# A decoder layer on one core: the next batch's cross-attention projections spread over head steps 0 to 3

## The diff under test

Before, all fifteen projection matmuls of the next batch are issued in step 0. After, steps 0 and 1 issue three each (keys and values of the first and the second 128 rows), step 2 six (the queries) and step 3 three (keys and values of the last 64 rows). ScalarE's second split moves from step 3 to 4, VectorE's from 4 to 5; the key transposes from 5 to 6 and their copies from 5 and 6 to 6 and 7; the query transposes and their copy from 7 to 8. In the tail, TensorE's two parts move from steps 7 and 9 to 8 and 10, ScalarE's from 8 to 9 and VectorE's from 10 to 11. No instruction is added or removed.

```diff
--- before.py
+++ after.py
@@ -644,21 +644,21 @@
 
     def dve_front(self, dve, b, par, j):
         k = self.k
-        if j in (3, 4):
-            dve.wait_ge(self.hi_ready.sem, self.hi_ready.value(b, j - 2))
+        if j in (3, 5):
+            dve.wait_ge(self.hi_ready.sem, self.hi_ready.value(b, (j - 1) // 2))
             for c in (0, 1) if j == 3 else (2,):
                 n = P if c < 2 else self.KEYS - 2 * P
                 kv = (self.Y[:, c * 256:(c + 1) * 256] if c < 2 else self.X[:, 0:256])[0:n]
                 kh = lambda lo: kv[:, lo:lo + P].rearrange("p (h d) -> p h d", h=self.HEADS)
                 last = dve.scalar_tensor_tensor(self.KS[0:n, c, :, 16:24], kh(0), 1 / WS, self.KS[0:n, c, :, 0:8],
                                                 ALU.mult, ALU.subtract)
-            if j == 4:
+            if j == 5:
                 for s in range(2):
                     q = self.X[:, 256 + s * P:256 + (s + 1) * P].rearrange("p (h d) -> p h d", h=self.HEADS)
                     last = dve.scalar_tensor_tensor(self.QS[:, par, s, :, 8:16], q, self.D ** -0.5 / WS,
                                                     self.QS[:, par, s, :, 0:8], ALU.mult, ALU.subtract)
             last.then_inc(self.lo_ready.sem, 1)
-        if j == 7:
+        if j == 8:
             dve.wait_ge(self.QT_ps.sem, self.QT_ps.value(b, 1))
             dve.tensor_copy(self.QT[:, par, :, :].rearrange("p g q -> p (g q)"), self.X.bitcast(F16))\
                 .then_inc(self.QT_ready.sem, 1)
@@ -676,27 +676,29 @@
 
     def pe_front(self, pe, b, par, j):
         k = self.k
+        def project(out, cols, whi, wlo, first):
+            n = cols.stop - cols.start
+            for i, (a, w) in enumerate(((self.XThi, whi), (self.XTlo, whi), (self.XThi, wlo))):
+                last = pe.matmul(out[0:n], a[:, cols], w, start=(first and i == 0), stop=(i == 2),
+                                 skip_group_check=True)
+            return last
+
         if j == 0:
             pe.wait_ge(self.XTlo_ready.sem, self.XTlo_ready.value(b, 1))
             pe.wait_ge(self.x_done.sem, self.x_done.value(b, -1))
-
-            def project(out, cols, whi, wlo, first):
-                n = cols.stop - cols.start
-                for i, (a, w) in enumerate(((self.XThi, whi), (self.XTlo, whi), (self.XThi, wlo))):
-                    last = pe.matmul(out[0:n], a[:, cols], w, start=(first and i == 0), stop=(i == 2),
-                                     skip_group_check=True)
-                return last
-
-            for c in range(2):
-                last = project(self.Y[:, c * 256:(c + 1) * 256], slice(c * P, (c + 1) * P),
-                               k.Wkv_hi[:, :], k.Wkv_lo[:, :], c == 0)
-            last.then_inc(self.kv01_ready.sem, 1)
+        if j in (0, 1):
+            last = project(self.Y[:, j * 256:(j + 1) * 256], slice(j * P, (j + 1) * P),
+                           k.Wkv_hi[:, :], k.Wkv_lo[:, :], j == 0)
+            if j == 1:
+                last.then_inc(self.kv01_ready.sem, 1)
+        if j == 2:
             for s in range(2):
                 project(self.X[:, 256 + s * P:256 + (s + 1) * P],
                         slice(self.MEM + s * P, self.MEM + (s + 1) * P), k.Wq_hi[:, :], k.Wq_lo[:, :], s == 0)
+        if j == 3:
             project(self.X[:, 0:256], slice(2 * P, self.KEYS), k.Wkv_hi[:, :], k.Wkv_lo[:, :], False)\
                 .then_inc(self.kvq_ready.sem, 1)
-        if j == 5:
+        if j == 6:
             pe.wait_ge(self.lo_ready.sem, self.lo_ready.value(b, 2))
             for half, bank in enumerate((self.Y, self.X)):
                 for u in (2 * half, 2 * half + 1):
@@ -722,7 +724,7 @@
 
     def act_front(self, act, b, par, j, first=False):
         k = self.k
-        if j in (2, 3):
+        if j in (2, 4):
             ready = self.kv01_ready if j == 2 else self.kvq_ready
             act.wait_ge(ready.sem, ready.value(b, 1))
             if j == 2 and not first:
@@ -734,14 +736,14 @@
                 act.activation(self.KS[0:n, c, :, 0:16].rearrange("p h (t d) -> p h t d", t=2), bc(kh(0), 2, 2),
                                ACT.Copy, scale=1 / WS)
                 last = act.activation(self.V32[0:n, par, c, :, 0:8], kh(P), ACT.Copy, scale=1 / WS)
-            if j == 3:
+            if j == 4:
                 for s in range(2):
                     q = self.X[:, 256 + s * P:256 + (s + 1) * P].rearrange("p (h d) -> p h d", h=self.HEADS)
                     act.activation(self.QS[:, par, s, :, 0:8], q, ACT.Copy, scale=self.D ** -0.5 / WS)
                     last = act.activation(self.QS[:, par, s, :, 16:24], q, ACT.Copy, scale=self.D ** -0.5 / WS)
             last.then_inc(self.hi_ready.sem, 1)
-        if j in (5, 6):
-            half = j - 5
+        if j in (6, 7):
+            half = j - 6
             act.wait_ge(self.KT_ps.sem, self.KT_ps.value(b, half + 1))
             act.copy(self.KT[:, par, 2 * half:2 * half + 2, :].rearrange("p g q -> p (g q)"),
                      (self.Y, self.X)[half].bitcast(F16)[:, 0:6 * P]).then_inc(self.KT_ready.sem, 1)
@@ -956,8 +958,8 @@
                     nb, npar, nh = self.head(b, par, h + 2)
                     self.pe_shift(pe, nb, npar, nh // 4)
                 self.pe_front(pe, b + 1, 1 - par, h)
-                if h in (7, 9):
-                    self.tail(b, pe=pe, j=(h - 7) // 2)
+                if h in (8, 10):
+                    self.tail(b, pe=pe, j=(h - 8) // 2)
                 if h % 4 == 0:
                     self.pe_values(pe, *self.unit(b, par, h // 4 - 1))
                 if h == 2:
@@ -1026,7 +1028,7 @@
                 self.dve_front(dve, b + 1, 1 - par, h)
                 if h == 3:
                     self.dve_output(dve, tail_st, b - 1, 1)
-                if h == 10:
+                if h == 11:
                     self.tail(b, dve=dve, j=1)
                 if h == 11:
                     self.dve_output(dve, tail_st, b, 0)
@@ -1073,7 +1075,7 @@
                     self.act_output(act, b - 1, 1)
                 if h == 9:
                     self.act_output(act, b, 0)
-                if h == 8:
+                if h == 9:
                     self.tail(b, act=act, j=0)
                 self.act_front(act, b + 1, 1 - par, h)
                 self.act_early(act, b + 2, h)
```

## What the kernel has to compute

```python
def _L0_xattn_ref(x, mem, Wq, Wkv, Wout, bout):
    HEADS = 16
    b, n, dim = x.shape                      # 16, 256, 128
    h = HEADS
    d = dim // h                             # 8
    scale = d ** (-0.5)
    mem_len = mem.shape[1]                   # 64
    q = x @ Wq
    xc = jnp.concatenate((mem, x), axis=1)
    kv = xc @ Wkv
    k, v = jnp.split(kv, 2, axis=-1)
    q, k, v = (to_heads(q), to_heads(k), to_heads(v))
    dots = jnp.einsum('bhid,bhjd->bhij', q, k) * scale
    mask = j_idx > i_idx + mem_len
    dots = jnp.where(mask[None, None], -jnp.inf, dots)
    attn = jax.nn.softmax(dots, axis=-1)
    out = jnp.einsum('bhij,bhjd->bhid', attn, v)
    out = out.transpose(0, 2, 1, 3).reshape(b, n, dim)
    return out @ Wout + bout

x = x + _L0_attn_ref(_layernorm(x), ...)
x = x + _L0_xattn_ref(_layernorm(x), ctx_1024, Wq, Wkv, Wout, bout)
x = x + _L0_ffn_ref(_layernorm(x), ...)
```

## Baseline

| what | value |
|---|---|
| median of the timed runs | 1477.96 us (1474.21 to 1482.11) |
| the profiled execution: its own time | 1467.2 us |
| its span in the profile | 1465.4 us |
| mean granted TensorE clock | 0.867 of 2.4 GHz |
| busy: TensorE matmuls | 1170.2 us (80%) |
| busy: TensorE weight loads | 798.8 us (55%) |
| busy: VectorE | 944.4 us (64%) |
| busy: ScalarE | 576.8 us (39%) |
| busy: GpSimd | 320.1 us (22%) |
| first and last projection matmul (L686) | 720.0 and 1223.6 us into the span |

### Profiler output for the unedited kernel

How to read it: one execution, slowest core, us unless ns; L and a number is a source line. 1 busy time by engine, 2 the same in 40 slices (tenths; PEclk the granted TensorE clock), 3 DMA queues, 4 the chain that set the end, 5 groups by cost and what they waited for, 6 DMA issues and landing times.

```text
span 1465.4 us, 37192 instructions
## 1 busy us (share of the span) xinstructions
PE 1170.2 (80%) x13562; PEld 798.8 (55%) x13651; DVE 944.4 (64%) x3517; ACT 576.8 (39%) x1305; POOL 320.1 (22%) x422
## 2 busy tenths in 40 slices
PE   2688988888888889788688888878888888379982
PEld 1355655556666656455445555545555555268882
DVE  4577777777776768567466766676666767423333
ACT  1244444434343434234145444444444444145450
POOL 6221110111111111111200020212202021435552
PEclk9999999999999999789578968787878878589996
DMA  4000000000000008990000000000000000022225
GB/s 102 1 9 2 9 2 9 2 9 1 3 8 2 9 2 173 200 175 2 1 5 2 2 15 0 15 0 15 13 2 15 0 15 0 22 59 71 70 67 176
DMA packets 61204, 47.04 MB, mean 32 GB/s; under 512 B 6317, under 2 KB 55376, under 8 KB 60576
## 3 DMA queue, kind: packets, MB, share of 16 engines
q1 hardware_dynamic: 56496, 36.71, 12.0%
q0 software_dynamic: 4592, 8.60, 1.8%
HBM read 17.57 MB, written 28.64 MB: 32 GB/s over the span
## 4 chain that ended last, share of the span: by engine, by line
PE 57%; DVE 24%; issue 11%; DMA 3%; ACT 2%; POOL 2%; SPq 1%; another core or an unknown queue 0%; DVEq 0%; POOLq 0%; ACTq 0%
PE ps L768 4%; PE ps L1656 4%; DVE x_mneg L778 4%; PE ps L380 4%; PE ps L1579 3%; PE ps L686 3%; PE ps L849 3%; PE ps L1424 3%; PE ps L1785 3%; PE ps L1632 2%; PE ps L818 2%; PE ps L1634 2%; DMA f_xs<-sorted_rows 2%; PE ps L1637 2%; PE ps L1668 2%
## 5 line engine op out<-in xcount | busy, mean ns | idle before, releaser
L838 ACT ACTIVATE x_E<-ps 128x512 f32<-128x512 f32 x256 | 153.9, 610 | 83.8 <-PE ps L818 80.3
L777 DVE TENSOR_REDUCE x_mneg<-ps 128x1 f32<-128x192 f32 x262 | 92.7, 354 | 134.2 <-PE ps L762 133.2
L768 PE MATMUL ps<-x_QM,x_KT 32*128 32x256 f16 (+2 forms) x771 | 115.9, 261 | 33.1 <-DVE x_QM L803 13.2
L778 DVE TENSOR_REDUCE x_mneg<-ps 128x1 f32<-128x320 f32 x262 | 125.9, 481 | 0.0
L768 PE MATMUL ps<-x_KT,x_QT 24*128 24x192 f16 (+1 forms) x524 | 117.3, 308 | 5.5 <-issue 5.5
L1555 POOL TENSOR_TENSOR a_rope<-a_qraw,rope_sb 128x144 f32<-128x144 f32 x36 | 18.0, 501 | 466.5 <-ACT a_sq L1511 466.5
L1645 ACT ACTIVATE a_E<-ps 128x512 f32<-128x512 f32 x128 | 77.0, 602 | 73.0 <-PE ps L1637 73.0
L1675 ACT COPY a_OT<-ps 128x448 f32<-128x448 f32 x65 | 34.6, 532 | 174.6 <-PE ps L1656 174.6
L768 PEld LDWEIGHTS ps<-x_QM,x_KT 32*128 32x128 f16 x771 | 57.1, 99 | 77.9 <-issue 41.4
L478 POOL DMA_INDIRECT expert_rows<-f_ost,f_idu x78 | 76.7, 983 | 82.3 <-DVE f_ost L447 53.5
L1589 DVE TENSOR_REDUCE a_mneg<-ps 128x2 f32<-128x256 f32 x132 | 55.2, 418 | 52.2 <-PE ps L1579 52.2
(11 more groups left out here) (363 smaller groups left out, 2943.4 us busy)
## 6 DMA issues: line engine op xcount, KB each, us to landing
sorted_rows<-pad_row SPq DMA_DIRECT2D x8, 2080.0 KB, 28.1
f_xs<-sorted_rows SPq DMA_DIRECT2D x39, 130.0 KB
f_y<-expert_rows SPq DMA_DIRECT2D x4, 1024.0 KB
ffn_raw<-in_L_ffn_W_dram SPq DMA_DIRECT2D x8, 256.0 KB, 2.6
out_dram<-f_y SPq DMA_DIRECT2D x8, 256.0 KB, 5.4
expert_rows<-f_ost,f_idu POOLq DMA_INDIRECT x78
sorted_rows<-r_rows,r_posu POOLq DMA_INDIRECT x64
ctx_all<-in_ctx_dram SPq DMA_DIRECT2D x1, 512.0 KB, 6.2
```

Of the source, the lines that this page charges most:

```text
L768: pe.matmul(out, weights, moving, start=start, stop=False, skip_group_check=True)
L777: dve.tensor_reduce(m[:, 0:1], S[:, 0:192], AX.X, ALU.max, negate=True)
L778: dve.tensor_reduce(m[:, 1:2], S[:, 192:512], AX.X, ALU.max, negate=True)\
L838: act.activation(self.E32[:, u % 2, h % 4, :], self.t_bank(h), ACT.Exp).then_inc(self.exp_done.sem, 1)
```

## On the chip

Slower: a run takes 1.9% more time than it did.

The changed kernel takes 1507.91 us (median of ten runs) beside 1477.37 us for the kernel before: a ratio of 1.0189, with a 95% interval of 1.0139 to 1.0238. Some executions of either kernel come out slower than its others (two of the ten here took 1646.04 and 1957.14 us): the medians count them all, while the ratios leave such ones out where enough others remain, and so can differ from the quotient of two medians. The changed kernel's profiled execution took 1514.5 us, with a span of 1512.7 us, so the two profiles stand 47.3 us apart where the medians stand 30.5 us apart.

What follows compares the result with a forecast made beforehand. TensorE and VectorE were taken to alternate as the last in cross-attention. A gain of 1.1 us less 0.3 us for later transposes gives 0.8 us in each of 16 rounds, 13 us: 1465 us, range 1447 to 1480 us.

Steps and rivals of the forecast that it cites:

- TensorE and VectorE take turns, and the longest wait is at the projections: In cross-attention each engine waits for the other, longest in step 0 behind projection and value matmuls, 2.88 + 1.83 us.
- The gain of the spreading: Cross-attention, steps 0 to 3: spreading the projections, after what later steps pay back, gains 1.1 us a round.
- the win: Step 0: three of four projection parts, about 0.72 us each, leave it, so the wait there is 2.16 us shorter.
- What steps 2 and 3 pay back: The projection part in step 2 is paid in full, 0.72 us; that in step 3 is half hidden, 0.36 us.
- The pieces that follow the projections one step later: Later transposes, those of the queries now in step 8 beside 24 value matmuls: 0.3 us a round taken off the gain.
- The way to a slower kernel that the prediction named: Moved key and query transposes paid in full, 21 us, spreading returns 11 us: 1488 us; slower by over 0.5%: chance 0.09.
- The clock was taken as given: Step 0 was put at the lower clock, 1.2 GHz; full-clock stretches have less to hide and lower the sum, unsized.

## Afterwards

### Why the prediction was wrong

The kernel became 1.9% slower (1507.91 us, before 1477.37) because the key chain moved one step later in each batch: the split of the last keys and the queries into high and low parts, and above all the twelve key transposes behind it, which went from step 5 to step 6. With only this chain and the copies of the keys put back to their old steps, everything else as changed, the kernel took 1480.75 us, each of its four runs faster than every run of the changed kernel, and the cross-attention stage 521.0 instead of 552.5 us in the profiles. The key transposes late, with the split early, still cost: 1505.89 us. (A batch has sixteen head steps; the lengths of steps here are taken between row maxima on VectorE and are means over fourteen batches of one profiled execution of each kernel.)

**What the move does.** In step 5 the twelve transposes (0.84 us) used to fill a wait that TensorE has anyway, until VectorE has made the shift columns. In the changed kernel this wait is empty, 0.85 us in the batch looked at, and the transposes come behind the shift transposes and, in odd batches, beside the router's logits. VectorE stands still meanwhile, 2.00 us in that batch. At the full clock steps 6 to 9 took 7.17 us in even and 7.40 us in odd batches, against 6.15 (on average) and 6.53 us with the key chain put back. That is 1.02 + 0.87 us for two batches, 15 us for sixteen. Where the clock fell to 1.2 GHz they took up to 9.40 and 10.32 us. The stage is 31.5 us longer than with the key chain put back, so the other half, about 16 us, goes with the clock.

**What the clock hangs on** is less certain. With twelve useless transposes put into step 5, which shortened that wait from 0.85 to 0.17 us, the clock was full through steps 6 to 9 in 11 of 14 batches instead of 6, and the stage took 534.7 us instead of 552.5, though it had more work. With only the key transposes late, where the wait of 0.85 us stands too, the clock was full in 4 of 14 batches; with the key chain in its old steps in 12. So the falls come more often behind the empty wait. But three odd batches of the changed kernel kept the full clock behind the same waits as the four that lost it, so something else takes part, and what it is stays open. In the timed runs the kernel with the useless transposes took 1501.62 us, with an interval too wide to tell it from the changed one, so the size of the clock's part rests on single profiled executions. The Trainium skill, "TensorE: Matmul & The Clock Gate", section "A second HAM failure mode: psum-queue depth-cycling", tells of another kernel in which TensorE idles briefly between groups of matmuls, often enough to make the clock swing between its two levels, at a cost in throughput. The trace of the changed kernel agrees in part: waits of 0.85 and 0.28 us stood ahead of the fall in the batch looked at, and ahead of no fall in three others.

**Point by point:**

- TensorE and VectorE take turns, and the longest wait is at the projections: right, but the projections were not all of it. In the even batches TensorE had no work for some 2 us on average inside that wait, before and after, and VectorE's longest wait fell from 5.9 to 5.3 us only. In the odd batches it fell from 3.3 to 4.5 us to 2.1 to 2.6 us.
- The gain of the spreading, put at 1.1 us a batch: too high. With the spreading alone, steps 0 and 1 won 1.13 us a batch and steps 2 to 5 lost 0.99; with what steps 6 to 9 won, 0.42 us were left, 7.5 us in the stage of the profile and nothing in the timed runs (1476.89 us beside 1477.12). One term was mis-sized: the win, put at 2.16 us, the whole of what left step 0, was 1.13 us (0.60 us of step 1 in even batches, 1.46 in odd ones). What steps 2 and 3 pay back, put at 0.72 + 0.36 us, was sized well with 0.99 us.
- The pieces that follow the projections one step later, put at 0.3 us a batch, and for the query transposes only: the step that failed. Query transposes and tail late by themselves made the stage 3.5 us longer, near those 0.3 us a batch (1483.70 us timed, with 0.5 to 2.3% slower as the interval), though not beside the value matmuls but in steps 10 to 15. The key transposes and the split ahead of them were taken as free at their new place and cost 1.95 us a batch in steps 6 to 9, 31 us in all.
- The way to a slower kernel that the prediction named, transposes paid in full in their new steps, 1488 us: the right place and the wrong size. It priced the key transposes at their own 0.84 us. At the full clock that is about what their chain cost, 0.95 us a batch; the other 1.0 us is the clock, which in more than half of the batches slowed the matmuls of the next steps.
- The clock was taken as given: the sum used durations at 1.2 GHz and said that at the full clock there was less to hide. That the order of the work can change which clock a stretch gets was left out.

The key transposes' price also depends on what is around them. With everything late but the projections all in step 0, as before, the kernel took more still (1526.40 us): steps 6 to 9 then ran below the full clock in all of the fourteen batches, 0.64 on average, and took 9.76 us.

### What to carry to other kernels

When a chain of small pieces is moved one step later, ask of each piece not only whether its new step has room, but what wait it was filling in the old one: here a chain with a piece of 0.84 us in it cost 1.95 us a batch by moving. Where TensorE's clock changes between two levels inside the stage, as here, look at the clock in the steps behind the move too: in the profiles it made about half of that price. Move the load that hurts (here the projections) and leave what follows in place, if its data are ready in time; here that avoids the loss, but by itself it won nothing in the timed runs (1476.89 us beside 1477.12).

### What the runs showed of the hardware

The time ahead of the cross-attention varied by 29 us between profiled executions whose self-attention code is the same, and the granted clock went with it. The kernel before, and the one with the key transposes alone late:

```profile
0.00:730.80 730.80, 594.60 (x7106) 399.01 (x7195) 510.49 (x1815) 264.07 (x570) 141.69 (x197) 0.92 0.19 36
```

```profile
0.00:760.10 760.10, 633.05 (x7195) 409.90 (x7195) 510.27 (x1815) 264.46 (x570) 141.77 (x197) 0.88 0.19 35
```

VectorE's busy time is the same to 0.2 us, TensorE's differs by 38 (89 matmul records are missing in the first trace, an estimated 7 us of it at the mean of its other matmuls). So spans of single profiled executions can't be compared over the whole kernel where the difference is below 2%. The stage that the change touches can be, beside the medians, but its clock varies too: within the execution of the changed kernel steps 6 to 9 took 7.40 us in one batch and 10.32 in another.

Step 1 of the even batches held on average 2.0 us in which TensorE had no work, in these kernels (1.97 us before, 2.06 with the spreading alone, 1.95 after), and step 1 of the odd ones 0.14 us or less. The spreading shortened step 1 by 0.60 us in even and 1.46 us in odd batches. Each pass of the loop body begins with an even batch, and batch 2, the first of the first pass, has none of the gaps that the others have (looked at in the same three kernels). For these gaps the profile names no releaser: in batch 8 of the kernel before TensorE stood still for 0.93 and 1.07 us ahead of score products, at 997.9 and 999.3 us. Whether the jump back to the start of the loop causes them wasn't tested.
